# Latent attention: output projection and outer norm of groups 0 to 2 inside the last pair's steps, and 64 rows a head in the score matmuls

**Profile.** How to read it: one execution, slowest core, us unless ns; L and a number is a source line. 1 busy time by engine, 2 the same in 40 slices (tenths; PEclk the granted TensorE clock), 3 DMA queues, 4 the chain that set the end, 5 groups by cost and what they waited for, 6 DMA issues and landing times. The chain is left out here.

```text
span 5160.7 us, 141547 instructions
## 1 busy us (share of the span) xinstructions
PE 4888.7 (95%) x46192; PEld 3069.9 (59%) x46192; DVE 3801.2 (74%) x8349; ACT 3585.5 (69%) x10733; POOL 3573.1 (69%) x4474
## 2 busy tenths in 40 slices
PE   7999999999999997899999997999999999999998
PEld 4666666666666664334444443666666666666664
DVE  5888888788888884455555544888888888888885
ACT  4888888888888884033333334888888888888885
POOL 6988888888888884211111105988888888888884
PEclk8999999999999998589998998999999999999998
DMA  2122122221222211000000002122121221212211
GB/s 74 46 57 54 45 61 50 56 53 44 61 51 55 53 45 35 5 2 4 3 3 3 3 1 58 47 58 53 44 62 49 55 54 44 62 48 55 56 44 33
DMA packets 296783, 217.39 MB, mean 42 GB/s; under 512 B 81996, under 2 KB 293576, under 8 KB 295112
## 3 DMA queue, kind: packets, MB, share of 16 engines
q1 hardware_dynamic: 296008, 207.74, 16.0%
HBM read 40.83 MB, written 1.05 MB: 8 GB/s over the span
## 5 line engine op out<-in xcount | busy, mean ns | idle before, releaser
L541 POOL TENSOR_TENSOR inv<-ssm,neg_half 128x8 f32<-128x8 f32 x768 | 1365.6, 1778 | 122.3 <-DVE ssm L860 55.0
L555 POOL TENSOR_TENSOR rot<-t 128x256 f32<-128x256 f32 x1536 | 1123.3, 751 | 328.9 <-DVE t L849 260.5
L732 ACT ACTIVATE prob<-ps,nmx,inv 128x96 f32<-128x96 f32 x3072 | 1288.2, 434 | 55.1 <-DVE nmx L846 42.7
L628 PE MATMUL ps<-w_qkv,xs 128*128 128x512 f32 x1536 | 875.2, 652 | 59.6 <-issue 30.4
L1374 ACT ACTIVATE ptl<-ps_l 128x1024 f32<-128x1024 f32 (+1 forms) x288 | 280.0, 977 | 647.0 <-PE ps_l L1236 508.5
L835 DVE TENSOR_REDUCE mx<-ps 128x4 f32<-128x384 f32 x768 | 424.8, 553 | 374.6 <-PE ps L655 371.9
L732 ACT ACTIVATION_READ_ACCUMULATOR prob<-ps,nmx,inv 128x1 f32 x3072 | 632.3, 206 | 0.0
L725 ACT COPY vt<-ps 128x256 f32<-128x256 f32 x768 | 286.4, 373 | 465.1 <-PE ps L666 453.8
L819 DVE TENSOR_TENSOR t<-ps,tab_s 128x256 f32<-128x256 f32 x1536 | 573.7, 413 | 38.7 <-issue 32.1
L827 DVE TENSOR_TENSOR prob<-prob,rec 128x384 f32<-128x384 f32 x768 | 562.8, 733 | 26.4
L716 ACT ACTIVATE sq<-ps 128x512 f32<-128x512 f32 x768 | 472.8, 616 | 111.2 <-PE ps L628 107.7
(11 more groups left out here) (190 smaller groups left out, 8101.9 us busy)
## 6 DMA issues: line engine op xcount, KB each, us to landing
vs<-vt SPq DMA_DIRECT2D x768, 96.0 KB, 2.2
vs<-vt SPq DMA_DIRECT2D x768, 64.0 KB, 2.0
vs<-vt SPq DMA_DIRECT2D x768, 32.0 KB, 1.8
xs<-x_a SPq DMA_DIRECT2D x384, 32.0 KB, 1.9
w_qkv<-in_L_ffn_Wqkv SPq DMA_DIRECT2D x48, 256.0 KB, 3.8
w_qkv<-in_L_ffn_Wqkv SPq DMA_DIRECT2D x48, 128.0 KB, 3.2
w_o<-in_L_ffn_Wo SPq DMA_DIRECT2D x12, 512.0 KB, 4.4
w<-in_L_ffn_W SPq DMA_DIRECT2D x12, 341.0 KB
```

Source lines behind the costliest of these rows:

```text
L541: nc.gpsimd.tensor_tensor(inv[:, n % 4], ssm[:, n % 2], neg_half[:, 0:2 * HU], ALU.pow).then_inc(z["inv_ready"], 1)
L555: nc.gpsimd.tensor_tensor(rot[:, n % 4, half[w]], t1[:, n % 2, half[w]], t2[:, n % 2, half[w]], ALU.add).then_inc(z["rotated_" + w], 1)
L628: pe.matmul(ps[:, j % 2, :], xs[:, j // UT % 2, :], w_qkv[:, 0:2, u * 256:(u + 1) * 256], start=True, stop=True).then_inc(z["qk_ready"], 1)
L732: e = nc.scalar.activation(prob[:, n % 2, h, :], scores[:, h % 2, h // 2, :], ACT.Exp, scale=inv[:, n % 4, h:h + 1], bias=nmx[:, n % 2, h: ...
```

**Starting point.**

| | us |
|---|---|
| median of 3 timed runs | 5177.82 |
| lowest, highest of them | 5175.47, 5184.58 |
| the profiled execution's own time | 5162.74 |
| its span in the profile | 5160.7 |
| latent attention, from its first item of pair 0 to its last output | 2199.9 to 3117 |

**Reference program.**

```python
x = x + 0.5 * ffn_stack(layernorm(x))     # six layers of windowed attention and feed-forward
x = x + latent_attention(layernorm(x))
x = x + 0.5 * ffn_stack(layernorm(x))     # the same six layers again
```

```python
q = concat([q_content, rope(q_rope)])     # 8 + 32 numbers a head
k = concat([k_content, rope(k_rope)])
scores = where(causal, q @ k.T / sqrt(40), -inf)
out = softmax(scores) @ v                 # 8 numbers a head, 16 heads: 128 channels
return out @ W_o
```

**Patch.** The block `outer_norm` between latent attention and the second stack is gone. A function `closing` on PE, ACT and DVE does projection and norm of one group in six stages, one stage a step: "turn", "project", "mean", "square", "var", "spread". Groups 0, 1 and 2 take steps 18 to 23, 24 to 29 and 30 to 35 of the last pair; group 3 goes through the six stages after the loop. GpSimd's four `norm_rstd` stand at the end of its queue. The stages use banks 4 and 5 and the SBUF of `ra`, `rb`, `qd`, `kd`. And `heads_rows` gives 64 rows a head in place of 41, in every score matmul of both passes.

```diff
@@ macaron_kernel
-        outer_norm(nc, z, "nc", n1 + G, x_res, x_a, ident, mean_w, ones_w, neg_half)
@@ latent_attention
-        lot = ptl[:, 0, :, :]
+        lot = ra
+        q1 = q0 + G
+        nb2 = NormBuffers(
+            M=ps[:, 4, :], V=ps[:, 5, :], src=lambda n: x_res[:, n * GT:(n + 1) * GT],
+            xc=lambda n: rb[:, n % 2, :], sq=lambda n: qd[:, n * GT:(n + 1) * GT],
+            ve=nsmall[:, 0, :], rs=nsmall[:, 1, :], dg=kd[:, 0:GT].rearrange("p (m w) -> p m w", w=P))
+        STAGES = ("turn", "project", "mean", "square", "var", "spread")
+        def closing_at(pair, t):
+            g, stage = divmod(t - (NI - AHEAD), len(STAGES))
+            return (STAGES[stage], g) if pair == PAIRS - 1 and g >= 0 else (None, 0)
@@ gpsimd, at the end
+            for n in range(G):
+                norm_rstd(nc, z, pool, nb2, neg_half, q1 + n, n)
@@ tensor
             def heads_rows(h):
-                return slice(64 * h, 64 * h + QS)
+                return slice(64 * h, 64 * h + 64)
+            def closing(stage, n):
+                if stage == "turn":
+                    pe.wait_ge(z["ol_normed"], (PAIRS - 1) * G + (n + 2))
+                    if n == 0:
+                        pe.wait_ge(z["s_read"], PAIRS * NI)
+                    else:
+                        pe.wait_ge(z["ln_centred"], q1 + n)
+                    for m in range(4):
+                        mm = pe.transpose(ps[:, 4, m * P:(m + 1) * P], oall[:, 4 * n + m, :], ident[:, :])
+                    mm.then_inc(z["lo_tr"], 1)
+                elif stage == "project":
+                    pe.wait_ge(z["lo_copied"], n + 1)
+                    if n >= 1:
+                        pe.wait_ge(z["ln_scaled"], q1 + n)
+                    pe.matmul(ps[:, 5, :], wl_o[:, :], lot[:, n % 2, :], start=True, stop=True).then_inc(z["lo_mm"], 1)
+                elif stage == "mean":
+                    pe.wait_ge(z["lo_added"], n + 1)
+                    norm_mean(nc, z, pe, nb2, mean_w, q1 + n, n)
+                elif stage == "var":
+                    norm_var(nc, z, pe, nb2, mean_w, q1 + n, n)
+                elif stage == "spread":
+                    norm_spread(nc, z, pe, nb2, ones_w, q1 + n, n)
                     if scores_at(pair, t) is not None:
                         scores(*scores_at(pair, t))
+                    closing(*closing_at(pair, t))
-            for n in range(G):
-                pe.wait_ge(z["ol_normed"], PAIRS * G + 1)
...
-                pe.matmul(ps[:, 2 + n % 2, :], wl_o[:, :], lot[:, n % 2, :], start=True, stop=True).then_inc(z["lo_mm"], 1)
+            for stage in STAGES:
+                closing(stage, G - 1)
@@ scalar, behind exps and outputs of a step
+                    stage, n = closing_at(pair, t)
+                    if stage == "square":
+                        norm_square(nc, z, act, nb2, q1 + n, n)
             outputs(PAIRS - 1, len(units) - 1)
+            norm_square(nc, z, act, nb2, q1 + G - 1, G - 1)
@@ vector
+            def closing(stage, n):
+                cols = slice(n * GT, (n + 1) * GT)
+                if stage == "turn":
+                    dve.wait_ge(z["lo_tr"], n + 1)
+                    nc.vector.tensor_copy(lot[:, n % 2, :], ps[:, 4, :]).then_inc(z["lo_copied"], 1)
+                elif stage == "project":
+                    dve.wait_ge(z["lo_mm"], n + 1)
+                    nc.vector.tensor_tensor(x_res[:, cols], ps[:, 5, :], x_res[:, cols], ALU.add).then_inc(z["lo_added"], 1)
+                elif stage == "mean":
+                    norm_centre(nc, z, dve, nb2, q1 + n, n)
+                elif stage == "var":
+                    norm_eps(nc, z, dve, nb2, q1 + n, n)
+                    norm_diagonal(nc, z, dve, nb2, ident, q1 + n, n)
+                elif stage == "spread":
+                    dve.wait_ge(z["rstd_ready"], q1 + n + 1)
+                    nc.vector.tensor_tensor(x_a[:, 1 + n * GT:1 + (n + 1) * GT], nb2.xc(n), nb2.V, ALU.mult).then_inc(z["ln_scaled"], 1)
                     if scores_at(pair, t) is not None:
                         maxima(*scores_at(pair, t))
+                    closing(*closing_at(pair, t))
             norm(PAIRS - 1, G - 1)
-            for n in range(G):
...
+            for stage in STAGES:
+                closing(stage, G - 1)
```

**Effect.** Change in run time: -1.4%.

The changed kernel takes 5109.2 us (median of 4 runs, 5104.7 to 5110.3) against 5178.8 of the kernel before in the same measurement: ratio 0.9863, 95% interval 0.9846 to 0.988. A second measurement gave 0.9883 (0.986 to 0.9906), 5113.8 us. The forecast was 5114, range 5098 to 5165. The profiled execution took 5104.7 us (span 5102.7), 0.4 us from the 5104.3 that the sum gave for it. That it is so close is luck: the move gave less than forecast, while the clock, the early stretch and a chance difference ahead of both gave more.

The account below looks back on a forecast made before the run. PE's own pace was taken as the bound, at half clock in stretches of 41-row matmuls. Move 16.2, pairs' clock 34.2 and early stretch 8 sum to 58.4 us; 5177.82 became 5119.4, less 5 for timed runs 5114, range 5098 to 5165.

Parts of the forecast that it names:

- The clock by rows: In the pairs of latent attention, 64 rows a head in place of 41 end the half-clock stretches: 34.2 us gained.
- The 5 us put in for more half clock in the timed runs: Half of 10 us that timed runs might lose in pairs 1 and 3, which 64 rows would also give back.
- The price of the rows: Score matmuls: 64 rows cost the same time as 41, 591 against 589 ns, so 0 us added.
- The early stretch: Ahead of pair 0's steps, 2160 to 2207 at half clock: 8 us gained, between 0 and 16.
- The chain that goes: Behind the last pair, 40.3 us of projection and norm shrink to group 3's 13.1: 27.2 us go, 25.4 to 29.2.
- the 3.8 of the upper bound: Group 3's remaining chain: four steps at half clock, each about 0.95 us more.
- I take 2.0, since the chain starts with full clock: Half-clock allowance of 2.0 us, between 0 and 3.8, on top of 11.1 us for group 3's chain.
- What comes in the steps: Groups 0 to 2 in steps 18 to 35 of the last pair add 11.0 us, between 6 and 17.
- the 3.2 us of cover: PE's waits for the exponential hide part of the moved stages: 8 even steps at 0.4 us.
- the 4.45 us a group: PE time of one group's moved stages in a stream; 13.4 us for three groups.
- The move as a whole: Projection and norm moved into the last pair's steps: 27.2 less 11.0 gives 16.2 us, from 8 to 23.
- Rule against row: The skill's rule counts recent PE busyness, not rows; by it 64 rows give nothing, leaving the move alone.

Follow-up runs that it names:

- the second profile: The kernel before, unchanged, profiled once more; 5175.5 us.
- move only: The changed kernel with 41 rows a head again in the score matmuls, the moved stages kept; 5164.9 us, ratio 0.9976 to the kernel before.
- the padded version: The changed kernel with content and value matmuls ahead of the pairs run over 128 rows, added ones zero; 5095.3 us, ratio 0.9849; 5093.9 in a later measurement.
- rows only: The kernel before with 64 rows a head in the score matmuls and nothing else; 5125.1 us, ratio 0.9907.

**Why the prediction was right, and where not.**

**The clock by rows: right.** The 34.2 us of the pairs came out as 36.3 (B, 831.3 less 795.0), and each point of the reading has its run: rows alone do it, the move does not, 48 rows do most, zeros in the added rows suffice. The 5 us put in for more half clock in the timed runs were less than what the second profile shows, 13.5 us in B; the first measurement, 5109.2, lies 4.8 under the forecast.

**The price of the rows: right**, 589 ns in both.

**The early stretch: 8 predicted, 9.8 measured, cause not settled.** A is 145.6 to 146.8 in all profiles with 48 or 64 rows and no padding ahead, and 156.6 and 155.6 in two with 41; but the third with 41 rows, move only, has 146.1. So 41 rows can also come up early, and I cannot call the whole 9.8 the rows' doing.

**The chain that goes: 27.2 predicted, 25.7 measured.** The remaining chain took 14.6 and not 13.1: all of its four stages on PE behind the turn ran at half clock, the 3.8 of the upper bound, where I took 2.0. The step that failed is "I take 2.0, since the chain starts with full clock"; the clock was at half already from project on. Moreover the 40.3 us of before were on the low side: without the move, with 64 or 48 rows, the same work took 49.2.

**What comes in the steps: 11.0 predicted, 16.2 measured** (C 94.5 less 81.4, D 7.4 less 4.3). This is the step that failed most, and it is the 3.2 us of cover and the 4.45 us a group. Step by step, the exponentials of pair 7 fall behind by 4.96 us from step 19 to 25 and by 4.81 from 25 to 31. From start to next start, group 1's five stages on PE take 0.58 + 1.05 + 1.05 + 0.98 + 1.06 = 4.7 us, so 4.45 was low, and no hole pays for any of it. The 0.27 us wait in the earlier trace rows was real, but two `keyed` back to back take 1.92 us, and with a stage between them 1.06 each, which eats 0.2 of it. First the two in the kernel before, then the last spread of the padded version:

```profile
3092.95 1.99 PE L1236 MATMUL ps_l<-qT,kT 41*128 41x512 f32 x8
3094.87 1.07 PE L1280 MATMUL ps_l<-sel,osb 128*128 128x18 f32 x8
```

```profile
3065.59 1.12 PE L239 MATMUL ps_l<-kd,ones_w 128*128 128x512 f32 x2 [1.28 <-DVE kd L275]
```

The wait of 1.29 us at the last spread came as forecast, but in the changed kernel the clock was at half behind it. In the padded version it was not, and D is 5.7 there: some 1.6 of the 5.2 us too many are clock, the rest is the cover and the price of the stages.

**The move as a whole: 16.2 predicted.** By the two profiles it gave 9.6 (25.7 less 16.2, rounded), by the runs 12.6 against the kernel before (5177.5 less 5164.9; the interval leaves 4 to 21), and 15.8 or 11.3 between rows only (5125.1) and the changed kernel (5109.2, 5113.8), in measurements of their own. By the profiles of those two it gave 18.4 (C, D and E: 134.9 against 116.5), since without the move E was 49.2 there. All lie inside the prediction's 8 to 23, and what the move is worth hangs on how long the old chain stands at half clock.

**The sum.** In the profiles 49.5 us come before pair 7 by clock and early stretch (42.2 predicted: A and B give 46.2, and 3.4 are the first stack's, by chance), and 9.6 from the move (16.2). The second stack took 1.1 more. The misses cancel: the clock's part was read rightly, the cover in the steps was not, and that the sum came so close is luck.

**Rule against row.** The Trainium skill's page "TensorE: Matmul & The Clock Gate", Part 1, speaks of how busy the PE has been. That explains the tail, where filled waits brought 2.4 GHz back. It does not explain the pairs by itself: there PE, in the kernel before, was busy 13.90 of 13.90 us at 0.51, and the same instructions with the same columns in the same order kept 2.4 GHz or fell to 1.2 by how many rows they named.

**What to carry to other kernels.**

When TensorE is busy but shown at half clock, look at how many rows its matmuls contract over; if the tiles have spare partitions that hold zeros on at least one side, name them in the matmul, since more rows cost no time here. Work moved into steps that an engine already fills is paid at full price, and a short wait in a row is no hole until one has seen that the steps around it do not lengthen. Lay two profiles of one unchanged kernel side by side before a difference of 10 us is put down to an edit.

**What the runs showed that I had not expected.**

- The number of rows acts below the strip of 32: 41 rows a head lost 36 and 50 us in B in the two profiles of the kernel before (60 in the version with the move), 48 rows 7.6.
- Added rows that are zero on both sides hold the clock as well as others (B 795.5).
- One and the same program differed by 13.5 us in B between two executions, by where and how long the clock fell; every us at half clock cost the pairs some 0.42 us.
- With half clock throughout, projection and norm behind the pairs take 49.2 us and not 40.3; two of the kernels had that, and neither profile of the kernel before. Why the clock stayed down there and not here is open.
